# Router chain of the last token tile interleaved with the first expert tiles in a GNN and mixture-of-experts kernel

**Trace summary.** One profiled execution on the slowest core, in us unless ns is written; L12 is line 12 of the kernel. 1 busy time (PEld: TensorE's weight loads), 2 busy tenths in 40 slices (PEclk: granted clock), 3 DMA queues, 4 the chain that ended last, 5 costly groups with the idle time before them and its releaser, 6 DMA issues.

```text
span 391.1 us, 8569 instructions
## 1 busy us (share of the span) xinstructions
PE 344.0 (88%) x2076; PEld 284.8 (73%) x2076; DVE 301.0 (77%) x924; ACT 165.7 (42%) x267; POOL 217.8 (56%) x219
## 2 busy tenths in 40 slices
PE   6999799997999999999998995999999999999300
PEld 2436587884786877868868984899999999998300
DVE  3779679969989899899895755887777767676167
ACT  2576485565673864765733212211222212222173
POOL 4460003028886857848666573647777777777500
PEclk9899899999999999999999998899999999999855
DMA  8999999899996996969969056589999999996197
GB/s 315 359 427 381 341 420 393 307 428 365 379 408 222 419 392 243 418 267 383 403 246 370 23 149 200 167 239 302 298 304 299 306 275 309 290 280 202 34 379 259
DMA packets 45561, 119.28 MB, mean 305 GB/s; under 512 B 7641, under 2 KB 19566, under 8 KB 37346
## 3 DMA queue, kind: packets, MB, share of 16 engines
q1 hardware_dynamic: 29090, 97.21, 67.0%
q10 hardware_dynamic: 11520, 13.26, 11.4%
q0 software_dynamic: 4928, 8.54, 6.0%
HBM read 104.02 MB, written 16.65 MB: 309 GB/s over the span
## 4 chain that ended last, share of the span: by engine, by line
PE 37%; DVE 32%; DMA 13%; ACT 9%; issue 5%; SPq 2%; POOL 1%; POOLq 0%; DVEq 0%; ACTq 0%
DVE adj_low L778 15%; PE bank L1195 9%; DMA adj_ring<-adj_t 8%; PE bank_pair L1209 5%; ACT adj_high L649 4%; PE bank L1209 4%; PE bank L1074 4%; DMA x_sb<-x 3%; PE bank L1189 2%; PE bank L1092 2%; ACT payload L664 2%; PE bank_pair L1206 2%; PE bank L1206 2%; DVE x_sb L1012 2%; PE bank L1088 2%
## 5 line engine op out<-in xcount | busy, mean ns | idle before, releaser
L778 DVE TENSOR_TENSOR adj_low<-adj_ring,adj_high 128x2048 fp32r<-128x2048 f32 x47 | 106.9, 2286 | 17.8 <-ACT adj_high L649 17.7
L585 POOL DMA_INDIRECT dispatched_rows<-payload,slot x64 | 90.3, 1411 | 48.0 <-DMA dispatched_rows<-pad_rows 17.7
L649 ACT CAST adj_high<-adj_ring 128x2048 fp32r<-128x2048 f32 x47 | 89.5, 1906 | 53.8 <-DMA adj_ring<-adj_t 31.7
L593 POOL DMA_INDIRECT expert_answers<-adj_ring,ans x90 | 88.5, 983 | 33.0 <-issue 20.0
L1088 PE MATMUL bank<-adj_high,z_hi 128*128 128x512 f32 (+1 forms) x200 | 80.0, 404 | 1.1 <-ACT adj_high L649 1.1
L1089 PE MATMUL bank<-adj_high,z_lo 128*128 128x512 f32 (+1 forms) x200 | 75.2, 380 | 0.0
L1074 PE MATMUL bank<-adj_ring,z_sb 128*128 128x128 f32 (+2 forms) x240 | 64.8, 421 | 2.5 <-DVE z_sb L764 2.5
L974 DVE TENSOR_SCALAR adj_ring<-bank,adj_ring 128x128 f32<-128x128 f32 x184 | 55.9, 345 | 9.8 <-PE bank L1195 7.3
L1195 PE MATMUL bank<-xt_sb,adj_ring 128*128 128x128 f32 x368 | 57.6, 280 | 0.1
L1074 PEld LDWEIGHTS bank<-adj_ring,z_sb 128*128 128x128 f32 x240 | 36.4, 194 | 23.9 <-issue 21.8
L1092 PE MATMUL bank<-adj_low,z_hi 128*128 128x512 f32 (+1 forms) x200 | 51.5, 382 | 0.2 <-DVE adj_low L778 0.2
(11 more groups left out here) (155 smaller groups left out, 422.0 us busy)
## 6 DMA issues: line engine op xcount, KB each, us to landing
adj_ring<-adj_t SPq DMA_DIRECT2D x64, 1024.0 KB, 9.0
adj_ring<-w_pack SPq DMA_DIRECT2D x52, 257.5 KB
adj_ring<-w_pack ACTq DMA_DIRECT2D x40, 257.5 KB
dispatched_rows<-pad_rows SPq DMA_DIRECT2D x8, 528.0 KB, 10.0
adj_ring<-expert_answers SPq DMA_DIRECT2D x8, 512.0 KB, 6.8
adj_ring<-dispatched_rows SPq DMA_DIRECT2D x52, 66.0 KB
adj_ring<-dispatched_rows ACTq DMA_DIRECT2D x40, 66.0 KB
out<-x_sb SPq DMA_DIRECT2D x8, 256.0 KB, 4.2
```

The costliest lines, as they stand in the source:

```text
L585: pool.indirect_dma_start(rows, bass.IndirectOffsetOnAxis(ap=slot[:, b, t, k:k + 1], axis=0), payload[:, b, t, k, :], None).then_inc(scatt ...
L593: pool.indirect_dma_start(y_tok, bass.IndirectOffsetOnAxis(ap=ans[:, s:s + 1], axis=0), y_sb[:, s, :], None, bounds_check=N * K - 1, oob_i ...
L649: nc.scalar.copy(high[:, m % PARTS], adj_sb[:, slot_of(g, k)]).then_inc(hi_ready, 1)
L778: v.tensor_tensor(low[:, m % PARTS], adj_sb[:, slot_of(g, k)], high[:, m % PARTS].bitcast(F32), ALU.subtract).then_inc(lo_ready, 1)
```

**Old kernel.**

| what | value |
|---|---|
| time, median of 3 runs | 393.07 us (391.39 to 393.65) |
| span of the profiled execution | 391.1 us |
| TensorE (PE) busy | 344.0 us, 88% |
| VectorE (DVE) busy | 301.0 us, 77% |
| ScalarE (ACT) busy | 165.7 us, 42% |
| GpSimd (POOL) busy | 217.8 us, 56% |
| mean DMA rate | 305 GB/s |

**Computes.**

```python
def gnn(x, adj, kernel, bias, beta):                 # x 4096 x 128, adj 4096 x 4096
    scale = jnp.reciprocal(jnp.sum(adj, axis=1) + beta)
    agg = adj @ x + beta[:, None] * x
    return scale[:, None] * agg @ kernel + bias

def ffn(x, Wr, br, W1, b1, W2, b2):                  # 64 experts, top 2, hidden 256
    logits = x @ Wr + br
    topk_logits, topk_idx = jax.lax.top_k(logits, 2)
    gates = jax.nn.softmax(topk_logits, axis=1)
    combine = zeros((T, 64)).at[arange(T)[:, None], topk_idx].add(gates)
    for e in range(64):
        h = jax.nn.relu(x @ W1[e] + b1[e])
        y = h @ W2[e] + b2[e]
        out = out + combine[:, e:e + 1] * y
    return out

x = x + gnn(layernorm(x), adj, ...)
x = x + ffn(layernorm(x), ...)
```

**Patch.** The last token tile's chain is cut into pieces on TensorE, and steps of the first expert tiles are placed between the pieces; VectorE's and ScalarE's orders follow. In the first octet ScalarE copies the turned rows out of PSUM (copy_early_xt) in place of VectorE. The loads of rows 0 to 3 are issued ahead of weights 4 to 7, and rows 4 to 7 after the last adjacency chunk is used. GpSimd scatters the first expert tile's answers ahead of the last token tile's rows. The gates (difference, exponential, reciprocal) are computed behind the last expert tile and no longer inside the first octet. The arithmetic is the same.

```diff
--- before.py
+++ after.py
@@ -486,10 +486,15 @@
             sp.wait_ge(early_table_ready, 1)
             starts = load_starts(SP, early_table, 0, SLOTS)
             sp.wait_ge(chunk_used, chunk_no(GROUPS - 1, 0))
-            for s in range(SLOTS):
+            for s in range(QUAD):
                 load_weights(sp, starts[s], s)
             wait_full_scattered(sp)
-            for s in range(SLOTS):
+            for s in range(QUAD):
+                load_rows(sp, starts[s], s)
+            for s in range(QUAD, SLOTS):
+                load_weights(sp, starts[s], s)
+            sp.wait_ge(chunk_used, chunk_no(GROUPS - 1, 1))
+            for s in range(QUAD, SLOTS):
                 load_rows(sp, starts[s], s)
             starts = load_starts(SP, early_table, SLOTS, SP_SLOTS)
             for s in range(SP_SLOTS):
@@ -577,6 +582,8 @@
                     pool.wait_ge(early_total_done, 1)
                 added = more[:, 0, :] if TILES_OF[g] > 1 else mask[:, b, span.start, :]
                 pool.tensor_tensor(seen[:], seen[:], added, ALU.add).then_inc(seen_ready, 1)
+                if g == GROUPS - 1:
+                    scatter_answers(0, 0)
                 pool.wait_ge(prefilled, 16 * PAD_DMAS)
                 pool.wait_ge(z1_ready, g + 1)
                 pool.wait_ge(slots_ready, g + 1)
@@ -585,16 +592,15 @@
                         pool.indirect_dma_start(rows, bass.IndirectOffsetOnAxis(ap=slot[:, b, t, k:k + 1], axis=0),
                                                 payload[:, b, t, k, :], None).then_inc(scattered[b], 16)
 
-            for g in range(GROUPS):
-                dispatch(g)
-
             def scatter_answers(turn, s):
                 lone_wait(pool, y_ready, turn * SLOTS + (s + 1 + DEEP), passed)
                 pool.indirect_dma_start(y_tok, bass.IndirectOffsetOnAxis(ap=ans[:, s:s + 1], axis=0),
                                         y_sb[:, s, :], None, bounds_check=N * K - 1,
                                         oob_is_err=False).then_inc(y_out[s], 16)
 
-            for s in range(SLOTS):
+            for g in range(GROUPS):
+                dispatch(g)
+            for s in range(1, SLOTS):
                 scatter_answers(0, s)
             pool.wait_ge(table_ready, 1)
             tiles = tiles_in_use(pool)
@@ -669,6 +675,11 @@
             def copy_z1t(g):
                 act.wait_ge(z1_turned, g + 1)
                 nc.scalar.copy(z1t[:, columns_of(g)], turn_ps[:, columns_of(g)]).then_inc(z1t_ready, 1)
+
+            def copy_early_xt(s):
+                act.wait_ge(x_turned, s + 1 + BUFS)
+                act.wait_ge(up_done, s + 1)
+                nc.scalar.copy(xt_sb[:, s % 2, :], xt_ps[s % 2][:, 0:P]).then_inc(xt_ready, 1)
 
             for k in FIRST_SPLITS:
                 round_chunk(0, k)
@@ -691,13 +702,15 @@
                     act.wait_ge(early_list_turned, 1)
                     nc.scalar.copy(early_table[:], early_ps[0:1, E:E + EARLY]).then_inc(early_table_ready, 1)
                 copy_agg(g)
+                if g == GROUPS - 1:
+                    copy_early_xt(0)
+                    copy_early_xt(1)
                 root(g)
                 normalise(g)
+                if g == GROUPS - 1:
+                    copy_early_xt(2)
                 copy_z1t(g)
             act.wait_ge(early_table_ready, 1)
-            act.wait_ge(diff_ready, 1)
-            nc.scalar.activation(ex[:], diff[:], ACT.Exp).then_inc(ex_ready, 1)
-
             act.sem_inc(y_ready, DEEP)
 
             def copy_y(turn, s):
@@ -708,6 +721,8 @@
 
             starts = load_starts(ACTIVATION, early_table, SLOTS + SP_SLOTS, SLOTS - SP_SLOTS)
             for s in range(SLOTS):
+                if s + 3 < SLOTS:
+                    copy_early_xt(s + 3)
                 copy_y(0, s)
                 if s >= SP_SLOTS:
                     load_tile(act, starts[s - SP_SLOTS], s)
@@ -732,6 +747,8 @@
                     copy_octet(turn)
             copy_octet(OCTETS - 1)
 
+            act.wait_ge(diff_ready, 1)
+            nc.scalar.activation(ex[:], diff[:], ACT.Exp).then_inc(ex_ready, 1)
             act.wait_ge(gates_done, 1)
             for c in range(OUT_STEPS):
                 act.wait_ge(y_back[c], 16)
@@ -890,17 +907,17 @@
             shifts(FULL)
             add_diag(FULL + 1)
             list_early()
+            dve.sem_inc(xt_ready, BUFS)
+            dve.sem_inc(h_ready, BUFS)
             choose(FULL)
-            for g in range(FULL + 1, GROUPS):
-                residual(g)
-                if g + 1 < GROUPS:
-                    add_diag(g + 1)
-                    place(g - 1)
-                    shifts(g)
-                else:
-                    shifts(g)
-                    place(g - 1)
-                choose(g)
+            residual(FULL + 1)
+            add_diag(FULL + 2)
+            place(FULL)
+            shifts(FULL + 1)
+            choose(FULL + 1)
+            residual(GROUPS - 1)
+            shifts(GROUPS - 1)
+            place(GROUPS - 2)
 
             def list_counts():
                 dve.wait_ge(total_done, 1)
@@ -955,10 +972,9 @@
                 own.after(v.tensor_tensor(gates[:, :, 1], ex[:], den[:], ALU.mult))
                 dve.sem_inc(gates_done, 1)
 
-            dve.sem_inc(xt_ready, BUFS)
-            dve.sem_inc(h_ready, BUFS)
-
             def copy_xt(turn, s):
+                if isinstance(turn, int) and s == 0:
+                    dve.wait_ge(xt_ready, SLOTS + BUFS)
                 dve.wait_ge(x_turned, turn * SLOTS + (s + 1 + BUFS))
                 dve.wait_ge(up_done, turn * SLOTS + (s + 1))
                 v.tensor_copy(xt_sb[:, s % 2, :], xt_ps[s % 2][:, 0:P]).then_inc(xt_ready, 1)
@@ -976,27 +992,25 @@
                 last.then_inc(h_ready, 1)
 
             steps = [(1, relu), (3, copy_xt)]
-            copy_xt(0, 0)
-            copy_xt(0, 1)
+            relu(0, 0)
+            choose(GROUPS - 1)
+            relu(0, 1)
             place(GROUPS - 1)
-            v.tensor_tensor(diff[:], top[:, :, 1], top[:, :, 0], ALU.subtract).then_inc(diff_ready, 1)
-            relu(0, 0)
-            copy_xt(0, 2)
-
-            for s in range(SLOTS):
-                ahead_once(0, s, steps)
-                if s == 0:
+            for s in range(1, SLOTS):
+                if s + 3 < SLOTS:
+                    relu(0, s + 1)
+                else:
+                    ahead_once(0, s, steps)
+                if s == 1:
                     list_counts()
-                if s == 1:
+                if s == 2:
                     list_totals()
-                if s == 2:
+                if s == 3:
                     list_experts()
-                if s == 3:
+                if s == 4:
                     list_starts()
                 if s == 5:
                     list_to_tables()
-                if s == 6:
-                    make_gates()
             dve.wait_ge(skip_ready, 1)
             dve.wait_ge(table_ready, 1)
             quads = quads_in_use(dve)
@@ -1005,6 +1019,8 @@
                     with dve.If(turn * 2 + half < quads):
                         ahead(dve, turn, half, quads, steps)
 
+            v.tensor_tensor(diff[:], top[:, :, 1], top[:, :, 0], ALU.subtract).then_inc(diff_ready, 1)
+            make_gates()
             for c in range(OUT_STEPS):
                 tiles = range(c * OUT_CH, (c + 1) * OUT_CH)
                 dve.wait_ge(y_back[c], 16)
@@ -1177,8 +1193,6 @@
                 for k in range(chunks_of(g)):
                     (split_chunk if is_split(g, k) else whole_chunk)(g, k, step)
             gnn(GROUPS - 1)
-            turn_z1(GROUPS - 1)
-            router(GROUPS - 1)
             pe.sem_inc(x_turned, BUFS)
             pe.sem_inc(up_done, BUFS)
             pe.sem_inc(down_done, DEEP)
@@ -1212,18 +1226,27 @@
 
             turn_x(0, 0)
             turn_x(0, 1)
-            ranks(GROUPS - 1)
             up(0, 0)
             turn_x(0, 2)
             up(0, 1)
+            turn_z1(GROUPS - 1)
+            router(GROUPS - 1)
+            down(0, 0)
+            up(0, 2)
+            ranks(GROUPS - 1)
+            turn_x(0, 3)
+            turn_x(0, 4)
             pe.wait_ge(seen_ready, GROUPS)
             mm(last_ps[:, 0:E], ones_b[:], seen[:], start=True, stop=True).then_inc(total_done, 1)
+            down(0, 1)
+            up(0, 3)
             steps = [(3, turn_x), (0, down), (2, up)]
-            for s in range(SLOTS):
+            pe.wait_ge(slots_ready, GROUPS)
+            for s in range(2, SLOTS):
                 if s == SLOTS - 1:
                     pe.wait_ge(skip_ready, 1)
                 ahead_once(0, s, steps)
-                if s == 4:
+                if s == 5:
                     pe.wait_ge(list_ready, 1)
                     nc.tensor.transpose(last_ps[0:3, 0:P], lst[:], ident[:])
                     mm(last_ps[:, P:2 * P], ones_f[:], again_diag[:], start=True, stop=True).then_inc(list_turned, 1)
```

**Outcome.** Change in run time: -0.81%.

The changed kernel takes 390.2 us (median; 386.56 to 394.16), the kernel before in the same session 393.28 us. The ratio is 0.9919 with a 95% interval of 0.9899 to 0.9940, so about 3.1 us less (2.4 to 4.0 by the interval). Three of its 20 runs (392.73 to 394.16 us) count as slow, being over 1.5% above the fastest, and stand outside the ratio. The profiled execution spans 388.5 us where the one of before spanned 391.1.

What follows compares the result with a forecast made beforehand. It took TensorE's order from the last adjacency product on as the bound, unless DMA held it back. 4.8 us less 1.0 for chain and VectorE, clock zero, gave 3.8 us: 389.3 us, 8 in 10 between 386.8 and 391.7.

Steps and rivals of the forecast that it cites:

- which engine sets the end: From the last adjacency product on, TensorE's order was to bound the kernel, busy 33.85 of 34 us among steady expert tiles.
- what the loads take back: In the steady expert tiles, DMA at a share of 0.98 might hold earlier work back; no us were subtracted for it.
- Where TensorE's time was to come from: In the 6 us from 236, TensorE idles 4.6 us; the third tile's up should come near 241.5, 4.8 us earlier.
- Its strongest way to a slower kernel: First tiles' loads come late, ScalarE's early copy delays the last root, chain slips some 5 us: 394.5 us; slower 0.07.
- The clock, counted as zero: In the 6 us after the idle stretch, a clock staying up could add up to 3 us; counted as zero.
- the term that was too small: After the moved expert work, some 1 us of the 4.8 us is given back to the chain and VectorE.
- The gates cost nothing at the end: Gates moved to the end should cost nothing, since VectorE waited 9.87 us there for the answers to come back.

**Why the prediction was right in direction and near in size.**

The main cause: TensorE does expert work while the last token tile's chain waits on other engines. Its first down product starts 4.8 us earlier after the last token tile's gnn product (3.96 us instead of 8.75), and most of the gain is carried by that order: with the ScalarE copies and the late gates undone, the kernel still was faster, by 2.3 us of the medians (ratio 0.9956, interval 0.9920 to 0.9991), against 3.1 us for the full change (0.9919, 0.9899 to 0.9940).

The forecast was 389.3 us, 3.8 us less than before; 390.2 was measured. The source of the gain was seen rightly. Two steps behind it were not: which engine sets the end, and what the loads take back. Below, the lead is how much sooner after that gnn product a step starts than in the kernel before; each lead is from one profiled execution of each kernel.

- **Where TensorE's time was to come from.** The prediction saw 4.6 us of idle TensorE in the 6 us from 236 and expected the third tile's up product near 241.5, 4.8 us earlier. It came at 241.08, 5.26 us earlier, with TensorE busy 4.07 us there in place of 1.40. That step was right.

- **Which engine sets the end.** The prediction began from TensorE's order as the bound of the kernel, since TensorE is busy 33.85 of 34 us among the expert tiles. That holds for the first tiles only. With the weights' loads halved from the ninth tile on and nothing else changed, TensorE began its last tile 1.89 us sooner (125.84 us after the gnn product in place of 127.73), but the last scatter of answers came at 130.82 in place of 130.91, and the time was 392.40 us (ratio 0.9987, 0.9955 to 1.0018). GpSimd scatters one tile's answers each 1.29 us (0.98 us of scatter and 0.30 between two), slower than TensorE's 1.23 us per tile when nothing holds it, and from the 25th scatter to the last it took 83.7 to 83.8 us in all six kernels profiled. What counts for the time is therefore the lead that GpSimd has at about the 25th scatter: 2.62 us with the full change, 2.65 at its last scatter, and the profiled span is 2.6 us shorter. The moved work helped because it let GpSimd, too, begin its run of scatters sooner.

- **The chain is not lengthened.** Its strongest way to a slower kernel was ScalarE standing at its early copy ahead of the last tile's root because weights and rows land late. It did not happen: ScalarE made the first copies at 237.32, the root ran at 238.03, and the rank product came at 242.02 against 242.28 before. A slip of the 5 us that it feared would have taken back the whole lead.

- **The clock, counted as zero.** The granted clock was 0.50 from 242 to 248 before and 1.00 after, as hoped. The prediction left it out of the sum, and no run shows a gain from it: with idle products of ones in the same waits and no work moved, the clock stayed at 1.00 as well, and the time was 392.88 us, ratio 0.9997 (0.9966 to 1.0028). In that run the lead reached 2.5 us at the third tile; VectorE, still busy 7.46 of 8 us from 248 on, cut it to 1.2 us by the sixth, and a late load took 1 us more. The moved work at half the clock was not run, so what the clock adds to it stays open. (The Trainium skill, page "TensorE: Matmul & The Clock Gate", section "HAM oscillation — how this bites in real kernels", tells of TensorE idling on waits and beginning its next work at 1.2 GHz; the trace before agrees, 1.40 of 6 us busy and then a clock of 0.50, which is that level.)

- **What is given back: the term that was too small.** The prediction gave back 1.0 us to the chain and VectorE and nothing to DMA, which it named only as a condition. VectorE's part was about as thought: TensorE waited 0.8 us for its relu and 0.6 for its list, and the lead is 3.7 us at the tenth tile and 4.2 at the fourteenth, 0.6 us below the first. DMA then took 2.0 us between the fourteenth and the seventeenth tile (lead 2.26 us). TensorE waited 1.55 us for rows whose load was issued at 262.02 and which were used at 266.92, a wait that the kernel before did not have. GpSimd, which had waited 1.23 us for the copy of the 17th tile's answers, waited again, 1.36 us, at the 25th, and the scatters' lead fell from 4.13 us at the 14th to 2.62. With the weights' traffic halved for all tiles from the ninth on, in both kernels, the lead stayed at 4.4 us there and was 4.16 at the last tile, instead of 2.70, and 4.22 at the last scatter, instead of 2.65; GpSimd's wait at the 25th scatter was gone too. So the sum should have been 4.8 less 0.6 for VectorE, less some 1.5 net for DMA: 2.7 us, where 3.8 was forecast. The times alone do not tell the two apart (2.4 to 4.0 us by the interval); the traces do, for the executions profiled. The DMA share of 0.98 in the steady stretch stood among the numbers that the prediction used, and the sum had no term for it. The share alone does not set the loss: with VectorE making the copies and the early gates again, it was 0.96 from 266 to 300, as with the full change, and TensorE's lead held (2.59 us at the fourteenth tile, 2.69 at the seventeenth).

- **Why DMA, when each tile moves the same bytes.** Starting the tiles sooner also needs their rows sooner: TensorE stood at the late rows 3.35 us after their issue. In the kernel before, the same tile's rows were used 4.46 us after their issue, and with VectorE making the copies and the early gates again 4.66, both without a wait. The issue of the weights ahead of them took 1.43 us on SyncE's queue where its neighbour took 0.33, and so put the rows back by 1.1 us. With the weights halved, an issue at the same place took 1.19 us, the rows were used 3.17 us after theirs, and nothing waited. So the full traffic belongs to the loss; how much of it is the late issue was not tried. (The Trainium skill, page "DMA: Bandwidth & Descriptors", section "Issuing engines are not separate DMA queues", says that transfers started by the scalar, sync and gpsimd engines all run on the same 16 DMA engines and interleave. The trace agrees as far as it goes: weights and rows from two queues and the scatters of a third together fill a share of 1.04 to 1.05 from 264 to 268.) Which transfer delayed the load of 262.02 wasn't singled out, nor why that issue took longer.

- **The gates cost nothing at the end, but with little to spare.** The prediction argued that VectorE had waited 9.87 us there. The result holds: the answers came 0.74 us behind the gates. The argument does not, so there is luck in it: the gate steps started 5.51 us behind VectorE's last relu, and ScalarE's table load of 1.28 us stands in their chain, so most of the 9.87 us was not theirs to use. What holds VectorE and ScalarE in those 5.5 us the trace does not name. Both loops run over 18 octets, of which the 92 tiles fill eleven and a half, and the profile does not count branches; that the empty turns are the 5.5 us was not tried.

**What to carry to other kernels.**

A dependent chain that leaves an engine idle is best filled with real work of the next stage, placed so that the chain's own steps are still issued on time; filler that only kept the clock up gave nothing clear of noise here (ratio 0.9997). Follow the lead stage by stage, counted from one common product, and on every engine: one that is busy nearly all the time is not yet the one that sets the end. TensorE was busy 33.85 of 34 us in the kernel before, and GpSimd, with pauses of 0.30 us between its scatters, set the pace. An earlier start also needs its loads sooner, and late loads took 2.0 us of TensorE's lead here. Before moving work into a long wait near the end, look where that engine is free to begin, not only how long it waited.

**What the runs showed of the hardware.**

- Keeping TensorE busy with products whose results nobody reads (4.81 of 6 us) kept the granted clock at 1.00 where it had fallen to 0.50 after 1.40 of 6 us.
- On SyncE's queue the issue of one 257.5 KB load took 0.33 us as a rule, and 1.43 us in a stretch at a DMA share of 1.01 (260 to 262 us). A full share is not needed for it: with the loads halved, one issue took 2.10 us, at 263.06 us, where the share from 263 to 265 was 0.49.
- GpSimd's indirect scatter of 128 rows took 0.98 us with 0.30 us between two of them. 65 steps of this took 83.7 to 83.8 us in each of the six kernels, and taking half of the weights' bytes away did not change that.
